# A chunked filter phase with the projection's first loads inside it: a convolution kernel on one NeuronCore

## The chip, the cores and the metric

The kernel runs on one core of a Trainium2 chip. The core has TensorE (PE in the rows: matrix products, with its own queue for weight loads, PEld), VectorE (DVE), ScalarE (ACT), GpSimd (POOL) and SyncE (SP, here only an issuer of DMAs), which run at the same time and wait for each other by semaphores. The metric is the device time of one execution in microseconds; lower is better.

## What is computed

Two blocks, each `x = x + f(groupnorm(x))`, over `x` of 32 images, 192 channels, 64 x 64 pixels, f32. The first block is windowed attention with 1 x 1 projections and 5 x 5 depthwise convolutions. The second is a 55 x 55 depthwise convolution whose filter is itself computed by a small network of two sine layers. Cut to what this case touches:

```python
def _L0_conv_ref(x, w_qk, b_qk, ..., w_v, b_v, ...):       # x is already group-normalised
    qk = conv2d(x, w_qk, b_qk, pad=0)                      # 1x1: the "projection"
    v = conv2d(x, w_v, b_v, pad=0)
    ...
def _L1_conv_ref(x, z, W1, b1, f1, W2, b2, f2, W3, deltas, shift, bias, distance_map):
    h = jnp.einsum('bchw,oc->bohw', z, W1) + b1[None, :, None, None]
    h = jnp.sin(f1 * h)
    h = jnp.einsum('bchw,oc->bohw', h, W2) + b2[None, :, None, None]
    h = jnp.sin(f2 * h)
    k = jnp.einsum('bchw,oc->bohw', h, W3)
    decay = jnp.exp(-distance_map * jnp.abs(deltas))
    k = k * (decay + shift)                                # 192 filters of 55x55
    ...                                                    # FFT convolution, + bias * x
```

## The kernel before

`program` runs six phases one after the other: `filter_phase`, `project_phase`, `depthwise_phase`, `attention_phase`, `stats1_phase`, `long_phase`. Each is a `Block`: one instruction list per engine, and a barrier over all engines between blocks, so a phase starts when the last engine of the one before has ended. Within a phase the order on each engine is that of the code, and only semaphores tie the engines together. No scheduler moves anything.

**filter_phase** computes the 192 filters of 55 x 55 = 3025 pixels and writes them to HBM as `kpad`, each in a row padded with zeros (7497 numbers, 59 to a filter row). Channels lie in two halves of 96 partitions (`KC`, `KP`); the hidden layers have 64 partitions. One PSUM bank holds 8 filter rows, 440 pixels, so a layer is seven matmuls (`rows`), the last of 385. The profile counts each such f32 matmul as two records. SP issues seven loads (the embedding `z`, the weights, `hid`, `chan`, and the distance map `dist`, broadcast to 96 partitions), and every engine waits for all seven. GpSimd clears `padded`. ScalarE makes `decay` by two exponentials. Then, for each of the two hidden layers: TensorE makes seven products (L133, L138); VectorE reads them out of PSUM into `arg` (L177) and brings the whole angle of 3025 pixels into the range of the sine in five steps (L182 to L186), each waiting for the one before through `step`; ScalarE takes the sine of all 3025 pixels (L156, L158) into `h1` or `h2`. The output layer runs half by half: seven matmuls (L146), then seven multiplies by `decay + shift` out of PSUM into `padded` (L192); the second half's matmuls reuse the banks and wait for the first half's multiplies. Two one-column additions put the bias on the filter's centre (L199). SP waits for them (`steps` at 28), stores `padded` by two DMAs (L122), and waits for their landing.

**project_phase** normalises each image and projects it. At its start SP issues the three weight loads and `mask` (L314, L315), then the loads of images 0 and 1 (L287, L289; 3 MB each, into `x_first` and `x_rest`, double buffered). The weights are read into `src`, a view of `tok[1]`, the output staging buffer. ScalarE copies the weights to high parts (L440 to L444), VectorE makes the low parts (L341, L343) and then runs `statistics` of image 0 (L371 and following, with sums across channels by TensorE, L500), normalises it and splits it; TensorE starts the loop over 32 images at L521 once VectorE has made the first low part (L408). In the loop ScalarE and VectorE copy products out of PSUM and SP stores them and loads image i + 2.

Of the kernel before, what the change touches and what calls it, by code (L numbers as in the profile page):

```python
# [30 lines left out]
KC = 2  # L31
KP = CHANNELS // KC
# [49 lines left out]

def filter_phase(nc, a, kpad):

# [4 lines left out]
    n_pix = K55 * K55  # L89
    rows = [(r, min(8, K55 - r)) for r in range(0, K55, 8)]  # L90
    with ExitStack() as ctx:
        sb = lambda n, s, d=F32: ctx.enter_context(nc.sbuf_tensor(n, s, d))
# [15 lines left out]
        ps = ctx.enter_context(nc.psum_tensor("f_ps", [P, 8, 512], F32))  # L108
        loaded, cleared, products, steps, funcs, stored = (
            sem(n) for n in ("f_loaded", "f_cleared", "f_products", "f_steps", "f_funcs", "f_stored"))  # L110
        LOADS = 7
        block = ctx.enter_context(nc.Block())

        @block.sync
# [14 lines left out]
        @block.tensor  # L129
        def _(pe):  # L130
            pe.wait_ge(loaded, 16 * LOADS)
            for i, (r, n) in enumerate(rows):
                m = pe.matmul(ps[0:HID, i, 0:n * K55], w1[:, :], z[:, r * K55:(r + n) * K55],  # L133
                              start=True, stop=True)
            m.then_inc(products, 1)
            pe.wait_ge(funcs, 3)
            for i, (r, n) in enumerate(rows):
                m = pe.matmul(ps[0:HID, i, 0:n * K55], w2[:, :], h1[:, r * K55:(r + n) * K55],  # L138
                              start=True, stop=True)
            m.then_inc(products, 1)  # L140
            pe.wait_ge(funcs, 4)
            for k in range(KC):
                if k:
                    pe.wait_ge(steps, 20)
                for i, (r, n) in enumerate(rows):
                    m = pe.matmul(ps[0:KP, i, 0:n * K55], w3[:, k * KP:(k + 1) * KP],  # L146
                                  h2[:, r * K55:(r + n) * K55], start=True, stop=True)
                m.then_inc(products, 1)

        @block.scalar  # L150
        def _(act):
            act.wait_ge(steps, 1)
            for k in range(KC):
                act.activation(decay[:, k, :], dist[:, :], ACT.Exp, scale=slope[:, k:k + 1]).then_inc(funcs, 1)
            act.wait_ge(steps, 7)
            act.activation(h1[:, :], turns[:, :], ACT.Sin).then_inc(funcs, 1)  # L156
            act.wait_ge(steps, 13)
            act.activation(h2[:, :], turns[:, :], ACT.Sin).then_inc(funcs, 1)  # L158

        @block.vector  # L160
        def _(dve):
            done = [0]

            def step(ins):

                done[0] += 1
                ins.then_inc(steps, 1)
                dve.wait_ge(steps, done[0])

            dve.wait_ge(loaded, 16 * LOADS)  # L170
            step(dve.scalar_tensor_tensor(slope[:, :], chan[:, 0, :], -1.0, chan[:, 0, :], ALU.mult, ALU.min))
            for layer in range(2):
                dve.wait_ge(products, layer + 1)
                if layer:
                    dve.wait_ge(funcs, 3)
                for i, (r, n) in enumerate(rows):
                    m = dve.tensor_scalar(arg[:, r * K55:(r + n) * K55], ps[0:HID, i, 0:n * K55],  # L177
                                          hid[:, 2 * layer:2 * layer + 1], hid[:, 2 * layer + 1:2 * layer + 2],
                                          ALU.add, ALU.mult)
                step(m)  # L180

                step(dve.tensor_scalar(turns[:, :], arg[:, :], inv2pi, magic, ALU.mult, ALU.add))  # L182
                step(dve.tensor_scalar(turns[:, :], turns[:, :], magic, None, ALU.subtract))
                step(dve.scalar_tensor_tensor(arg[:, :], turns[:, :], -c1, arg[:, :], ALU.mult, ALU.add))
                step(dve.scalar_tensor_tensor(arg[:, :], turns[:, :], -c2, arg[:, :], ALU.mult, ALU.add))
                step(dve.tensor_scalar(turns[:, :], arg[:, :], pi, -pi, ALU.min, ALU.max))  # L186
            dve.wait_ge(cleared, 1)
            for k in range(KC):
                dve.wait_ge(products, 3 + k)
                for i, (r, n) in enumerate(rows):  # L190
                    dst = view(padded[:, k, :], (HEIGHT - 1 - PAD55 + r) * U55 + MID55 - PAD55, [[U55, n], [1, K55]])
                    step(dve.scalar_tensor_tensor(  # L192
                        dst, decay[:, k, r * K55:(r + n) * K55].rearrange("p (a b) -> p a b", b=K55),
                        chan[:, 1, k:k + 1], ps[0:KP, i, 0:n * K55].rearrange("p (a b) -> p a b", b=K55),
                        ALU.add, ALU.mult))
            centre = (HEIGHT - 1) * U55 + MID55
            assert done[0] == 27, done[0]
            for k in range(KC):
                m = dve.tensor_tensor(padded[:, k, centre:centre + 1], padded[:, k, centre:centre + 1],  # L199
                                      chan[:, 2, k:k + 1], ALU.add)  # L200
            step(m)

# [9 lines left out]

def project_phase(nc, a, qkv):

# [26 lines left out]
    with ExitStack() as ctx:  # L241
        sb = lambda n, s, d=F32: ctx.enter_context(nc.sbuf_tensor(n, s, d))
        sem = lambda n: ctx.enter_context(nc.semaphore(n))
        x_first = [[sb(f"a_x_first{i}{h}", [P, PX]) for h in range(2)] for i in range(2)]
        x_rest = [sb(f"a_x_rest{i}", [P, PX]) for i in range(2)]
        first_hi = [sb(f"a_first_hi{h}", [P, PX], F32R) for h in range(2)]
# [7 lines left out]
        w_rest_lo = sb("a_w_rest_lo", [BIAS_HI + 1, QKV], F32R)  # L254
        mask = sb("a_mask", [P, 2, 2, P])
        st = sb("a_st", [P, 3, CHUNKS * 6])
# [5 lines left out]

        w_src = tok[1][:, :, :, :, :].rearrange("p g e h n -> p (g e h n)")
        src = [w_src[:, n * QKV:(n + 1) * QKV] for n in range(3)]
        w_landed, w_split, ones = sem("a_w_landed"), sem("a_w_split"), sem("a_ones")
        x_landed = [sem(f"a_x_landed{i}") for i in range(2)]
        stored = [sem(f"a_stored{i}") for i in range(2)]
# [16 lines left out]
        def _(sp):  # L284
            def load(i, par):
                for h in range(2):
                    sp.dma_start(x_first[par][h][:, :], a["x_ch"][bass.ds(i, 1), 0:P, h, :].rearrange("o c n -> (o c) n")  # L287
                                 ).then_inc(x_landed[par], 16)
                    sp.dma_start(x_rest[par][h * REST:(h + 1) * REST, :],  # L289
                                 a["x_ch"][bass.ds(i, 1), P:CHANNELS, h, :].rearrange("o c n -> (o c) n")  # L290
                                 ).then_inc(x_landed[par], 16)

# [1216 lines left out]
def program(nc, a, out, scratch):  # L1509
# [5 lines left out]
    norm = scratch("norm", [CHANNELS, 2, IMAGES])  # L1515
    filter_phase(nc, a, kpad)
    project_phase(nc, a, qkv)
    depthwise_phase(nc, a, qkv, qkc)
# [58 lines left out]
```

## Time and profile before

| | us |
|---|---|
| median of 3 runs | 13568.33 |
| lowest and highest | 13566.19, 13575.68 |
| the profiled execution, whole | 13564.17 |
| its span in the trace | 13562.5 |

In that execution TensorE is busy for 96% of the span, VectorE for 82%, ScalarE for 61%, GpSimd for 37%. The page cuts the span in 40 slices of 339 us; TensorE's tenths are 6 in the first and 8 or 9 in all others but one of 7, and the first slice holds the whole filter phase and the projection's start. The views are read from the page down: the page says which engine is short of time, the waits say who stands for whom in a stretch, and the timeline gives the order and length of single instructions there. Times in the rows are microseconds from the span's start unless marked ns.

### The profile page before, as it was taken

What the parts mean: (1) busy time and instruction counts of PE and PEld (TensorE: products, weight loads), DVE (VectorE), ACT (ScalarE), POOL (GpSimd) and SP (SyncE); (2) the same over time, 40 slices, a digit from 0 to 9 for tenths busy, and PEclk for the clock granted to TensorE, in tenths of its full rate; (3) what the DMA queues carried; (4) which work ended last, traced back from release to release, by engine and by line L of the source; (5) the groups of instructions that cost most, each with busy time, mean ns of one, the idle gap of its engine ahead of it and who ended that gap; (6) DMA issues with size and microseconds to landing.
All of it is one profiled execution on the core that took longest, in us unless ns stands there. A gap on an engine that the chain in (4) does not pass through costs nothing. (4 is left out here: it accounts for less than half of the span.)

```text
span 13562.5 us, 232173 instructions
## 1 busy us (share of the span) xinstructions
PE 13066.3 (96%) x75776; PEld 10992.0 (81%) x75776; DVE 11161.1 (82%) x14321; ACT 8262.7 (61%) x10990; POOL 4974.3 (37%) x4380
## 2 busy tenths in 40 slices
PE   6999989999998999999999999879999999999999
PEld 5999967777776777777777777579999999999999
DVE  5666657777776888888888888789999999999999
ACT  4777744444443777777777777645555555555555
POOL 1111122222222666666666666423333333333332
PEclk9999999999999999999999999989999999999999
DMA  5999888888887555555555555444444444444443
GB/s 158 258 258 255 246 271 284 276 283 278 281 289 233 131 140 138 140 138 140 139 140 140 141 141 141 113 129 116 126 128 127 114 128 128 128 114 128 128 127 88
DMA packets 1788986, 2327.31 MB, mean 172 GB/s; under 512 B 43521, under 2 KB 1544897, under 8 KB 1739073
## 3 DMA queue, kind: packets, MB, share of 16 engines
q1 hardware_dynamic: 1702658, 1839.83, 45.1%
q0 software_dynamic: 86016, 484.84, 16.2%
q14 instruction: 301, 2.47, 0.1%
q8 instruction: 11, 0.18, 0.0%
HBM read 1507.09 MB, written 817.40 MB: 171 GB/s over the span
## 5 line engine op out<-in xcount | busy, mean ns | idle before, releaser
L77 PE MATMUL e_ps<-e_xh,e_th 128*128 128x480 f32 (+7 forms) x8640 | 2947.9, 341 | 67.8 <-DVE e_xl L1460 67.1
L79 PE MATMUL e_ps<-e_xh,e_tl 128*128 128x480 f32 (+7 forms) x8640 | 2955.2, 342 | 0.0
L78 PE MATMUL e_ps<-e_xl,e_th 128*128 128x480 f32 (+7 forms) x8640 | 2948.1, 341 | 0.0
L1107 DVE TENSOR_REDUCE c_nmax<-c_ps_s 128x2 f32<-128x512 f32 x2048 | 1407.5, 687 | 762.4 <-PE c_ps_s L962 709.5
L1067 ACT ACTIVATE c_prob<-c_ps_s,c_nmax 128x256 f32<-128x256 f32 x4096 | 1716.7, 472 | 407.3 <-DVE c_nmax L1107 379.9
L1398 POOL TENSOR_TENSOR e_g<-e_t 128x3777 f32<-128x3777 f32 x192 | 1246.0, 6489 | 1430.5 <-DVE e_xl L1460 1402.9
L77 PEld LDWEIGHTS e_ps<-e_xh,e_th 128*128 128x128 f32 x8640 | 1621.7, 188 | 156.1 <-DVE e_xl L1460 71.9
L78 PEld LDWEIGHTS e_ps<-e_xl,e_th 128*128 128x128 f32 x8640 | 1623.9, 188 | 86.8
L79 PEld LDWEIGHTS e_ps<-e_xh,e_tl 128*128 128x128 f32 x8640 | 1622.2, 188 | 80.7
L1430 ACT ACTIVATE e_th<-e_g 128x1920 fp32r<-128x1920 f32 x384 | 1584.4, 4126 | 6.2 <-PE e_ps L79 4.1
L1457 DVE TENSOR_TENSOR e_tl<-e_g,e_th 128x1920 fp32r<-128x1920 f32 x384 | 1522.2, 3964 | 8.1 <-ACT e_th L1430 4.7
L77 PE MATMUL b_ps<-b_xh,b_th 128*128 128x512 f32 x3456 | 1411.4, 408 | 64.9 <-DVE b_xl L689 64.9
L674 ACT ACTIVATE b_th<-b_t 128x384 fp32r<-128x384 f32 x576 | 532.3, 924 | 1506.0 <-PE b_ps L79 1464.0
L78 PE MATMUL b_ps<-b_xl,b_th 128*128 128x512 f32 x3456 | 1410.3, 408 | 0.0
L79 PE MATMUL b_ps<-b_xh,b_tl 128*128 128x512 f32 x3456 | 1408.2, 407 | 0.0
L654 POOL DMA_DIRECT2D b_t<-in_w x1152 | 595.0, 517 | 1946.2 <-DVE b_tl L686 1842.4
L970 PEld LDWEIGHTS c_ps_p<-c_ident,c_prob 128*128 128x128 f32 x8192 | 1018.1, 140 | 282.1 <-issue 0.9
L970 PE MATMUL c_ps_p<-c_ident,c_prob 128*128 128x128 f32 x8192 | 1225.3, 272 | 0.0
L1430 ACT ACTIVATE e_th<-e_t 128x1920 fp32r<-128x1920 f32 x192 | 782.6, 4076 | 716.9 <-PE e_ps L79 666.8
L467 ACT ACTIVATE a_tok<-a_ps 128x576 f32<-128x576 f32 x832 | 954.9, 1190 | 394.6 <-PE a_ps L525 370.4
L903 POOL TENSOR_TENSOR c_x1t<-c_attn,c_rcx 128x384 f32<-128x384 f32 x512 | 624.4, 1219 | 1433.6 <-DVE c_attn L1134 1428.2
L986 PE MATMUL c_ps_w<-c_probT,c_v 128*64 128x256 f32 x8192 | 1110.0, 392 | 0.6 <-issue 0.3
(151 smaller groups left out, 27644.0 us busy)
## 6 DMA issues: line engine op xcount, KB each, us to landing
e_t<-kpad POOLq DMA_DIRECT2D x384, 944.8 KB, 10.6
b_t<-in_w POOLq DMA_DIRECT2D x1152, 96.0 KB, 6.0
q<-a_tok SPq DMA_DIRECT2D x32, 3072.0 KB, 17.0
k<-a_tok SPq DMA_DIRECT2D x64, 1536.0 KB, 10.1
v<-a_tok SPq DMA_DIRECT2D x32, 3072.0 KB, 20.0
b_raw_v<-v SPq DMA_DIRECT2D x24, 4096.0 KB, 30.3
b_raw_q<-q SPq DMA_DIRECT2D x24, 4096.0 KB, 18.4
b_raw_k<-k SPq DMA_DIRECT2D x24, 4096.0 KB, 32.0
```

The costliest lines, as they stand in the source:

```text
L77: pe.matmul(out, w_hi, x_hi, start=start, stop=False)
L78: pe.matmul(out, w_hi, x_lo, start=False, stop=False)
L79: return pe.matmul(out, w_lo, x_hi, start=False, stop=stop)
L467: act.activation(place(k), product(k), ACT.Copy).then_inc(prod_free[slot(k)], 1)
L903: pool.tensor_tensor(pair(x1t[h][:, :], w % HW), attn[w % 2][:, :].rearrange("p (b h d) -> p b h d", b=2, h=HEADS), pair(rcx[h][:, 0, :], ...
L970: m = pe.transpose(ps_p[:, u % 2, e * TOKENS + kb * P:e * TOKENS + (kb + 1) * P], prob[:, u, e, kb * P:(kb + 1) * P], ident[:, :])
L986: m = pe.matmul(ps_w[HP * e:HP * (e + 1), 0:TOKENS], vs[p][:, kb, 2 * two + e, :], probT[two][:, e, kb, :, :].rearrange("p b t -> p (b t)" ...
L1067: act.activation(prob[:, h, b, :], ps_s[:, h % 2, b * TOKENS:(b + 1) * TOKENS], ACT.Exp, bias=nmax[:, h, b:b + 1]).then_inc(expd, 1)
L1107: dve.tensor_reduce(nmax[:, h, :], ps_s[:, h % 2, :].rearrange("p (b t) -> p b t", b=2), AX.X, ALU.max, negate=True).then_inc(maxed, 1)
L1398: pool.tensor_tensor(g[:, :], t[p][:, 0:TL55 - PW], t[p][:, PW:TL55], ALU.subtract).then_inc(g_made, 1)
L1430: act.activation(taps(th[s][:, :]), matrices(p, s), ACT.Copy).then_inc(hi, 1)
L1457: dve.tensor_tensor(taps(tl[s][:, :]), matrices(j % 2, s), taps(th[s][:, :].bitcast(F32)), ALU.subtract).then_inc(lo, 1)
```

## The change

`filter_phase` is cut into the seven chunks of rows all the way through. `arg` and `turns` become two small buffers each of one chunk; `h1`, `h2`, `decay` and `padded` stay whole. A list `order` gives the sequence of (layer, chunk) for TensorE and VectorE alike: all seven chunks of layer 0, two of layer 1, and then, in turn, the two output halves of chunk r (layers 2 and 3) and chunk r + 2 of layer 1. Hidden and output products have a ring of four PSUM banks each. Every engine waits for single chunks. The multiplies into `padded` no longer wait for each other. The centre correction comes right behind its own chunk (`CENTRE`, the fourth). SP stores the zero borders when GpSimd has cleared `padded`, and each chunk's rows when its two halves are made, 18 DMAs for two.

`project_phase` now calls `filter_phase` after reserving the buffers of image 0, a new `w_src` (no longer a view of `tok[1]`) and `mask`, and hands it `ahead`, which issues the loads of image 0, of the weights and of the mask on SP's queue behind the filter's own seven loads and ahead of its stores. Only image 1's load stands at the projection's start. All buffers allocated later move to other SBUF addresses. The loop is the same.

```diff
+def load_image(sp, a, i, x_first, x_rest, x_landed):
+    rest = CHANNELS - P
+    for h in range(2):
+        sp.dma_start(x_first[h][:, :], a["x_ch"][bass.ds(i, 1), 0:P, h, :].rearrange("o c n -> (o c) n")
+                     ).then_inc(x_landed, 16)
...
-def filter_phase(nc, a, kpad):
+def filter_phase(nc, a, kpad, ahead):
...
+    order = [(0, r) for r in range(R)] + [(1, 0), (1, 1)]
+    for r in range(R):
+        order += [(2, r), (3, r)] + ([(1, r + 2)] if r + 2 < R else [])
+    RING = 4
...
-        arg = sb("f_arg", [HID, n_pix])
-        turns = sb("f_turns", [HID, n_pix])
+        arg = [sb(f"f_arg{i}", [HID, FULL]) for i in range(2)]
+        turns = [sb(f"f_turns{i}", [HID, FULL]) for i in range(2)]
...
-            sp.wait_ge(steps, 28)
-            for k in range(KC):
-                sp.dma_start(kpad[k * KP:(k + 1) * KP, :], padded[:, k, :]).then_inc(stored, 16)
-            sp.wait_ge(stored, 16 * KC)
+            ahead(sp)
+
+            def store(n0, n1):
+                for k in range(KC):
+                    sp.dma_start(kpad[k * KP:(k + 1) * KP, n0:n1], padded[:, k, n0:n1]).then_inc(stored, 16)
+
+            sp.wait_ge(cleared, 1)
+            store(0, top * U55)
+            store((top + K55) * U55, LEN55)
+            for i, (r, n) in enumerate(rows):
+                sp.wait_ge(made, made_to(i))
+                store((top + r) * U55, (top + r + n) * U55)
+            sp.wait_ge(stored, 16 * KC * (R + 2))
...
+            for layer, r in order:
+                if layer < 2:
+                    i = hidden.index((layer, r))
+                    if i >= RING:
+                        pe.wait_ge(hid_taken, i - RING + 1)
+                else:
+                    i = outer.index((layer, r))
+                    if i >= RING:
+                        pe.wait_ge(made, outer_taken(i - RING))
+                if layer == 1:
+                    pe.wait_ge(sines, hidden.index((0, r)) + 1)
+                elif layer >= 2:
+                    pe.wait_ge(sines, hidden.index((1, r)) + 1)
...
+                pe.matmul(bank(layer, r), w, x[:, px(r)], start=True, stop=True).then_inc(products, 1)
...
+            for i, (layer, r) in enumerate(hidden):
+                act.wait_ge(args, i + 1)
+                act.activation((h1, h2)[layer][:, px(r)], turns[i % 2][:, 0:wide(r)], ACT.Sin).then_inc(sines, 1)
...
+            def angles(layer, r):
...
+                dve.wait_ge(hid_taken, i + 1)
+                if i >= 2:
+                    dve.wait_ge(sines, i - 1)
+                step(dve.tensor_scalar(tu, ar, inv2pi, magic, ALU.mult, ALU.add))
+                step(dve.tensor_scalar(tu, tu, magic, None, ALU.subtract))
+                step(dve.scalar_tensor_tensor(ar, tu, -c1, ar, ALU.mult, ALU.add))
+                step(dve.scalar_tensor_tensor(ar, tu, -c2, ar, ALU.mult, ALU.add))
+                dve.tensor_scalar(tu, ar, pi, -pi, ALU.min, ALU.max).then_inc(args, 1)
...
-def project_phase(nc, a, qkv):
+def project_phase(nc, a, qkv, kpad):
...
+        def ahead(sp):
+            load_image(sp, a, 0, x_first0, x_rest0, x_landed[0])
+            for n, w in enumerate(("w_first", "w_rest", "w_bias")):
+                sp.dma_start(src[n], a[w]).then_inc(w_landed, 16)
+            sp.dma_start(mask[:, :, :, :], a["mask"]).then_inc(w_landed, 16)
+
+        filter_phase(nc, a, kpad, ahead)
...
-            for n, w in enumerate(("w_first", "w_rest", "w_bias")):
-                sp.dma_start(src[n], a[w]).then_inc(w_landed, 16)
-            sp.dma_start(mask[:, :, :, :], a["mask"]).then_inc(w_landed, 16)
-            for par in range(2):
-                load(par, par)
+            load(1, 1)
```

VectorE, in the middle of the filter phase, before: a layer's angles are made whole, then the multiplies follow half by half (`f_arg`, `f_turns` are the angle and its whole turns, `f_ps` the products in PSUM, `f_padded` the filters).

```order
L182 TENSOR_SCALAR f_turns<-f_arg 64x3025 [waits f_steps]
L183 TENSOR_SCALAR f_turns<-f_turns 64x3025 [waits f_steps]
L184 SCALAR_TENSOR_TENSOR f_arg<-f_turns,f_arg 64x3025 [waits f_steps]
L185 SCALAR_TENSOR_TENSOR f_arg<-f_turns,f_arg 64x3025 [waits f_steps]
L186 TENSOR_SCALAR f_turns<-f_arg 64x3025 [waits f_steps]
L192 SCALAR_TENSOR_TENSOR f_padded<-f_decay,f_chan,f_ps 96x8x55 [waits f_products,f_cleared,f_steps]
L192 SCALAR_TENSOR_TENSOR f_padded<-f_decay,f_chan,f_ps 96x8x55 [waits f_steps] x5
L192 SCALAR_TENSOR_TENSOR f_padded<-f_decay,f_chan,f_ps 96x7x55 [waits f_steps]
```

The same place after, one round of the second part: the angle steps of one chunk of layer 1, then the two multiplies of an earlier chunk.

```order
L221 TENSOR_SCALAR f_arg<-f_ps,f_hid 64x440 [waits f_products]
L226 TENSOR_SCALAR f_turns<-f_arg 64x440 [waits f_sines,f_hid_taken]
L227 TENSOR_SCALAR f_turns<-f_turns 64x440 [waits f_steps]
L228 SCALAR_TENSOR_TENSOR f_arg<-f_turns,f_arg 64x440 [waits f_steps]
L229 SCALAR_TENSOR_TENSOR f_arg<-f_turns,f_arg 64x440 [waits f_steps]
L230 TENSOR_SCALAR f_turns<-f_arg 64x440 [waits f_steps]
L236 SCALAR_TENSOR_TENSOR f_padded<-f_decay,f_chan,f_ps 96x8x55 [waits f_products] x2
```

The five whole steps have become five for each of seven chunks, and the multiplies stand between them.

TensorE, from the end of layer 0 on, after: products of the output halves (96 rows) stand between those of layer 1 (64 rows), one wait for a sine and a free bank each, where before each group of seven had one wait.

```order
L196 MATMUL f_ps<-f_z,f_w 64x385 [waits f_hid_taken]
L196 MATMUL f_ps<-f_h,f_w 64x440 [waits f_sines,f_hid_taken] x2
L196 MATMUL f_ps<-f_h,f_w 96x440 [waits f_sines] x2
L196 MATMUL f_ps<-f_h,f_w 64x440 [waits f_sines,f_hid_taken]
L196 MATMUL f_ps<-f_h,f_w 96x440 [waits f_sines] x2
```

And before, where the end of layer 1 meets the output layer:

```order
L138 MATMUL f_ps<-f_h,f_w 64x440 [waits f_funcs]
L138 MATMUL f_ps<-f_h,f_w 64x440 x5
L138 MATMUL f_ps<-f_h,f_w 64x385
L146 MATMUL f_ps<-f_h,f_w 96x440 [waits f_funcs]
L146 MATMUL f_ps<-f_h,f_w 96x440 x5
```

What moved is that a product waits for one chunk's sine and not for a layer's.

SP's queue, from the last filter load on, before:

```order
L119 DMA f_dist<-in_dist 96x3025
L122 DMA kpad<-f_padded 96x7497 x2
L91 UNCONDITIONAL_BRANCH
L283 UNCONDITIONAL_BRANCH
L314 DMA a_tok<-in_w_first 128x576
```

After, the same place:

```order
L155 DMA f_dist<-in_dist 96x3025
L86 DMA a_x_first<-in_x_ch 128x2048
L88 DMA a_x_rest<-in_x_ch 64x2048
...
L309 DMA a_w_src<-in_w_first 128x576
...
L310 DMA a_mask<-in_mask 128x512
L160 DMA kpad<-f_padded 96x2124 [waits f_cleared]
...
L160 DMA kpad<-f_padded 96x472 [waits f_made]
```

The eight loads of image 0, the weights and the mask have come in front of every store, and the stores have become many.

## Rows read from the trace of the kernel before

**Rows 1.** The page: its head and the busy time of TensorE.

```profile
span 13562.5 us, 232173 instructions
...
PE 13066.3 (96%) x75776; PEld 10992.0 (81%) x75776; DVE 11161.1 (82%) x14321; ACT 8262.7 (61%) x10990; POOL 4974.3 (37%) x4380
```

**Rows 2.** Waits, 0 to 175: engine, line, waited for: total, times, longest.

```profile
PE a_ps_sums L500 <- DVE a_t L366: 58.1, 2, 56.3
```

**Rows 3.** Timeline, filter phase: start, length, engine, line, work, idle time before.

```profile
11.30 10.34 PE L133 MATMUL f_ps<-f_z,f_w 32*64 32x440 f32 x14 [11.30 <-DMA f_dist<-in_dist]
...
17.01 1.28 ACT L156 ACT_TABLE_LOAD   x1
...
21.77 4.53 DVE L177 TENSOR_SCALAR f_arg<-f_ps,f_hid 64x440 f32<-64x440 f32 x7 [10.33 <-PE f_ps L133]
26.33 1.73 DVE L182 TENSOR_SCALAR f_turns<-f_arg 64x3025 f32<-64x3025 f32 x1
...
29.86 3.30 DVE L184 SCALAR_TENSOR_TENSOR f_arg<-f_turns,f_arg 64x3025 f32<-64x3025 f32 x1
...
38.30 2.73 ACT L156 ACTIVATE f_h<-f_turns 64x3025 f32<-64x3025 f32 x1 [20.00 <-DVE f_turns L186]
...
81.36 4.83 DVE L192 SCALAR_TENSOR_TENSOR f_padded<-f_decay,f_chan,f_ps 96x440 f32<-96x440 f32 x7 [13.36 <-PE f_ps L146]
...
101.63 0.23 DVE L199 TENSOR_TENSOR f_padded<-f_padded,f_chan 96x1 f32<-96x1 f32 x2
...
126.47 0.37 SPq L314 DMA_DIRECT2D a_tok<-in_w_first  x1
```

**Rows 4.** The DMAs that write kpad, 0 to 175.

```profile
L122 SPq DMA_DIRECT2D kpad<-f_padded x2: 337/382/428, 101.9 to 102.3; - x2
...
DMA to landing us min/median/max: 15.1/19.5/23.8
```

**Rows 5.** Timeline, the projection's start.

```profile
132.99 0.68 ACT L440 ACTIVATE a_w_hi<-a_tok 128x576 fp32r<-128x576 f32 x1 [62.22 <-DMA a_mask<-in_mask]
...
135.53 0.75 DVE L343 TENSOR_TENSOR a_w_rest_lo<-a_tok,a_w_rest_lo 97x576 fp32r<-97x576 f32 x1
...
145.35 4.84 DVE L371 BATCH_NORM_STATS2 a_st<-a_x_first 128x6 f32<-128x512 f32 x8 [9.08 <-DMA a_x_rest<-in_x_ch]
...
170.25 0.60 PE L521 MATMUL a_ps<-a_w_hi,a_first_hi 128*128 128x288 f32 x1 [11.79 <-DVE a_first_lo L408]
```

**Rows 6.** Timeline: tiny instructions of ScalarE and VectorE.

```profile
158.95 0.20 ACT L450 ACTIVATE a_t<-a_var 128x2 f32<-128x2 f32 x1 [20.66 <-DVE a_var L389]
...
159.85 0.17 DVE L208 TENSOR_SCALAR a_t<-a_t 128x2 f32<-128x2 f32 x1
...
160.25 0.16 DVE L393 SCALAR_TENSOR_TENSOR a_shift<-a_mean,a_rstd 128x2 f32<-128x2 f32 x1
```

**Rows 7.** Groups by shape, 0 to 175: count, busy us, mean ns, idle before.

```profile
L177 DVE TENSOR_SCALAR f_arg<-f_ps,f_hid 64x440 f32<-64x440 f32 x12 | 7.9, 719 | 23.6 <-PE f_ps L138 13.3 <-PE f_ps L133 10.3
```

**Rows 8.** DMA issues, 0 to 200: count, KB each, median us to landing.

```profile
f_dist<-in_dist SPq DMA_DIRECT2D x1, 1134.4 KB, 6.9
...
a_tok<-in_w_first SPq DMA_DIRECT2D x1, 288.0 KB, 3.1
...
f_w<-in_w3t SPq DMA_DIRECT2D x1, 48.0 KB, 2.6
```

**Rows 9.** Windows: busy us (count) of PE, PEld, DVE, ACT, POOL; clock, DMA, GB/s.

```profile
175.00:1700.00 1525.00, 1434.42 (x10457) 1399.17 (x10456) 973.79 (x1335) 1147.53 (x967) 246.25 (x63) 0.99 0.89 253
```

**Rows 10.** Timeline of TensorE in the loop's start.

```profile
172.81 0.44 PE L521 MATMUL a_ps<-a_w_hi,a_first_hi 128*128 128x288 f32 x1
173.05 0.44 PE L522 MATMUL a_ps<-a_w_lo,a_first_hi 128*128 128x288 f32 x1
...
173.82 0.29 PE L521 MATMUL a_ps<-a_w_hi,a_first_hi 128*128 128x288 f32 x1
173.96 0.29 PE L522 MATMUL a_ps<-a_w_lo,a_first_hi 128*128 128x288 f32 x1
```

More of the change, by code:

```diff
@@ L90, in filter_phase @@
     rows = [(r, min(8, K55 - r)) for r in range(0, K55, 8)]
+    R = len(rows)
+    FULL = 8 * K55
+    px = lambda r: slice(rows[r][0] * K55, (rows[r][0] + rows[r][1]) * K55)
+    wide = lambda r: rows[r][1] * K55
+    order = [(0, r) for r in range(R)] + [(1, 0), (1, 1)]
+    for r in range(R):
+        order += [(2, r), (3, r)] + ([(1, r + 2)] if r + 2 < R else [])
+    RING = 4
+    CENTRE = next(i for i, (r, n) in enumerate(rows) if r <= PAD55 < r + n)
+    place_of = {lr: i for i, lr in enumerate(order)}
+    hidden = [lr for lr in order if lr[0] < 2]
+    outer = [lr for lr in order if lr[0] >= 2]
+    top = HEIGHT - 1 - PAD55
     with ExitStack() as ctx:
@@ L131, in _ @@
             pe.wait_ge(loaded, 16 * LOADS)
[L132 to L148, printed above, removed]
+            for layer, r in order:
+                if layer < 2:
+                    i = hidden.index((layer, r))
[9 more added lines that the diff above has]
+                    pe.wait_ge(sines, hidden.index((1, r)) + 1)
+                if layer == 0:
+                    w, x = w1[:, :], z
+                elif layer == 1:
+                    w, x = w2[:, :], h1
+                else:
+                    w, x = w3[:, (layer - 2) * KP:(layer - 1) * KP], h2
+                pe.matmul(bank(layer, r), w, x[:, px(r)], start=True, stop=True).then_inc(products, 1)
@@ L150, in _ @@
         @block.scalar
         def _(act):
-            act.wait_ge(steps, 1)
+            act.wait_ge(sloped, 1)
             for k in range(KC):
[L154 to L158, printed above, removed]
+                act.activation(decay[:, k, :], dist[:, :], ACT.Exp, scale=slope[:, k:k + 1]).then_inc(decayed, 1)
@@ L168, in step @@
                 dve.wait_ge(steps, done[0])
-            dve.wait_ge(loaded, 16 * LOADS)
[L171 to L201, printed above, removed]
+            def angles(layer, r):
+                i = hidden.index((layer, r))
+                ar, tu = arg[i % 2][:, 0:wide(r)], turns[i % 2][:, 0:wide(r)]
+                dve.wait_ge(products, place_of[layer, r] + 1)
+                dve.tensor_scalar(ar, bank(layer, r), hid[:, 2 * layer:2 * layer + 1],
+                                  hid[:, 2 * layer + 1:2 * layer + 2], ALU.add, ALU.mult).then_inc(hid_taken, 1)
+                dve.wait_ge(hid_taken, i + 1)
[6 more added lines that the diff above has]
+                dve.tensor_scalar(tu, ar, pi, -pi, ALU.min, ALU.max).then_inc(args, 1)
@@ new lines, in filters @@
+            def filters(k, r):
+                r0, n = rows[r]
+                dve.wait_ge(products, place_of[2 + k, r] + 1)
+                dst = view(padded[:, k, :], (top + r0) * U55 + MID55 - PAD55, [[U55, n], [1, K55]])
+                dve.scalar_tensor_tensor(
+                    dst, decay[:, k, px(r)].rearrange("p (a b) -> p a b", b=K55), chan[:, 1, k:k + 1],
+                    bank(2 + k, r).rearrange("p (a b) -> p a b", b=K55), ALU.add, ALU.mult).then_inc(made, 1)
+            dve.wait_ge(loaded, 16 * LOADS)
@@ new lines, in _ @@
+            dve.scalar_tensor_tensor(slope[:, :], chan[:, 0, :], -1.0, chan[:, 0, :], ALU.mult, ALU.min).then_inc(sloped, 1)
+            for layer, r in order:
+                if layer < 2:
+                    angles(layer, r)
+                else:
+                    if (layer, r) == (2, 0):
+                        dve.wait_ge(cleared, 1)
+                        dve.wait_ge(decayed, KC)
+                    filters(layer - 2, r)
+                if (layer, r) == (3, CENTRE):
+                    centre = (HEIGHT - 1) * U55 + MID55
+                    dve.wait_ge(made, made_to(r) - 2)
+                    for k in range(KC):
+                        dve.tensor_tensor(padded[:, k, centre:centre + 1], padded[:, k, centre:centre + 1],
+                                          chan[:, 2, k:k + 1], ALU.add).then_inc(made, 1)
@@ L261, in project_phase @@
         sums = lambda o: ps_sums[:, o:o + 1]
[L263 to L266, printed above, removed]
+        w_split, ones = sem("a_w_split"), sem("a_ones")
         stored = [sem(f"a_stored{i}") for i in range(2)]
```

36 lines of the change are left out of this document (22 added, 14 removed).

## The prediction, made before the changed kernel was run

> **What bounds the kernel now.** The page first: TensorE is busy for 13066 of 13562.5 us [rows 1], so what matters is where it is not. The waits of the first 175 us show it: TensorE stands 58.1 us before the group sums of the projection's first image, nearly all in one wait [rows 2], and ScalarE 62.2 us for the projection's weights and mask [rows 5]. Behind that lies the filter phase, read next in order of time [rows 3]. It is a relay: one engine works on all 3025 pixels while the others stand. TensorE makes 14 passes over seven chunks from 11.30, VectorE takes over at 21.77, ScalarE has one long sine at 38.30, the same again for the second layer, then the two output halves, whose centre correction ends at 101.86. Two stores of the whole filter follow; the second, issued at 102.3, lands 23.8 us later [rows 4], and the next phase's first load is issued at 126.47 [rows 3]. Nothing else runs in those 24.6 us. In the projection the statistics begin at 145.35, when the image has landed, and the first matmul of the loop at 170.25 [rows 5]. From there on the work is the same in both kernels. So everything the change can win lies between 11.30 and 170.25, and it counts in full, since the six phases follow one another with a barrier between them and no work of the loop can start before 170.25 now.
>
> **Part 1, the filter in chunks of 440 pixels.** The number of TensorE passes stays. VectorE's five steps per layer become five steps per chunk, 70 instructions for 10. Their price for 440 columns comes from two rows each, the 3025-column one [rows 3] and a tiny one [rows 6]: tensor_scalar 1.73 us against 0.17, so 0.17 + 440 x 0.516 ns = 0.40; scalar_tensor_tensor 3.30 against 0.16, so 0.62. Between two dependent steps lie 0.03 us (the last chunk's read ends at 21.77 + 4.53 = 26.30, the next step starts at 26.33). The read out of PSUM is 0.72 us for this very shape [rows 7]; its pitch without a wait is 4.53/7 = 0.65, so an instruction that isn't waited for hides 0.07. One angle chunk is thus 0.72 + 0.03 + 2 x 0.43 + 2 x 0.65 + 0.40 - 0.07 = 3.24 us, say 3.22; the last one, 385 columns, 2.96. A filter multiply took 4.83/7 = 0.69 with its wait; now without it, 0.62. ScalarE's sine of 440 is 0.20 + 440 x 0.834 ns = 0.57 (2.73 for 3025, 0.20 for 2) [rows 3, 6].
>
> VectorE then does 14 angle chunks and 14 multiplies, about 54 us, and is the engine that sets the pace. A TensorE chunk is 10.34/7 = 1.47 us (two records of 0.735). Walking the new order: the first product is there at 11.30 + 1.47 + 0.13 = 12.9. ScalarE's table for the sine is in at 18.3 [rows 3], before VectorE needs the first sine at about 20. Layer 0 ends at 12.9 + 6 x 3.22 + 2.96 = 35.2, two chunks of layer 1 at 41.6, two multiplies at 42.85. The product of the next angle chunk stands behind two others that wait for the sine of 39.0, so it comes at 39.05 + 3 x 1.47 + 0.13 = 43.6: VectorE waits 0.75 us. After that a round is 3.22 + 1.24 = 4.46 us on VectorE and 4.41 on TensorE, so VectorE stays the bound by a hair. Four rounds and 0.35 for the centre correction: 61.8. The last angle chunk ends at 64.75, its sine at 65.3, then two matmuls of 385 columns, 2.6 us, which nothing covers any more, and a last multiply: **68.65**. In the profile of before this point is 101.86.
>
> Here a rule of the Trainium skill speaks against the change (VectorE: DVE Perf Modes, the section on the TRN2 errata): each instruction that reads SBUF pays a fixed latency, so tile to at least 512 elements. The 0.17 and 0.03 us above are that price in the rows: the 60 added instructions cost some 12 us of VectorE time. With the page's fixed term of 58 cycles, 0.06 us, it would be an estimated 4 us, and the phase would end some 8 us earlier. The tiny rows are this trace's own, so 0.17 stands.
>
> **Part 2, stores chunk by chunk.** The zero borders go out from about 13.5, when GpSimd's memset is done, behind the loads ahead of them; rows of a chunk follow when made. In the old trace 96 x 7497 x 4 bytes twice, 5.76 MB, went in 24.2 us, 238 GB/s. A chunk of rows is 96 x 472 x 4 x 2 = 363 KB, 1.5 us at that rate, against a round of 4.46. So only the last pair is left uncovered: SP sees the last multiply 0.03 later, its second DMA is issued 0.4 after that [rows 4], and it lands in between 2.6 us (48 KB) and 3.1 us (288 KB) [rows 8]; for 159 KB I take 2.9. Last landing 72.0, and 0.4 for the block's end as now (126.1 to 126.47): the next phase starts at **72.4** for 126.47, **54.1 us** less. Writes of 1.9 KB runs do not occur in this phase's trace; the bounds are 2.3 us for the tail and, at half the old rate, 1.5 us more.
>
> **Part 3, the first image, the weights and the mask ahead.** They are issued by SP right behind the seven filter loads, 4192 KB, 17 us at the loop's 253 GB/s [rows 9], landed by about 30, before SP's first chunk store at 42.9. SP's border stores stand behind them, and nobody waits for those. At the new phase's start ScalarE begins its weight copies after 0.2 us instead of 6.5; VectorE waits for the second of them and has made both low parts 3.3 us later (132.99 to 136.28), and goes straight into the statistics, since the image has landed: the 9.08 us of idle time in front of them go [rows 5]. From the statistics to the loop's first matmul are 24.9 us and unchanged. So 0.2 + 3.3 + 24.9 = 28.4 us for 43.8: **15.4 us**. Image 1 is now loaded at the phase's start and has some 26 us before VectorE turns to it, 3 MB take 12. GpSimd's memset of the ones rows, 3.5 us, is still covered.
>
> **Sum.** 54.1 + 15.4 = 69.5 us; the first loop matmul at 100.8 for 170.25. Against the profiled execution, 13564.17 us, this gives 13494.7; that execution is 4.2 us below the median, 13568.33, so **13499** for the median.
>
> **Rivals.**
> (a) TensorE leaves its lower clock level. In the loop's start the step between records of 288 columns falls from 0.24 us to 0.14 [rows 10], that is from 0.83 ns a column, 1.2 GHz, towards 2.4 GHz. The filter's records stand at 0.735 us for 440 columns, 1.67 ns a column, two columns' time of the lower level, from the first to the last of a burst of 10.3 us [rows 3]: I read them as cold throughout. In the new order TensorE is busy almost without gap from 39 to 64. If it rises, the wait of 0.75, half the first product's time and half of the last two matmuls go: 2.8 us, 13496.
> (b) The loads ahead hold up the filter's own. The distance load takes 6.9 us to land and starts everything [rows 8]. If the 4192 KB share the engines with it instead of following, it lands up to 17 us later: 13516 at most. Against it: it is ahead of them in the same queue.
> (c) Small-run stores are slow. It decides from 363 KB / 4.46 us = 81 GB/s down; at 40 GB/s the seven chunks take 9 us each and the end is some 28 us later, 13527.
> (d) The 15.4 us are handed back: the loop keeps DMA busy at 0.89 [rows 9], and if transfers set its pace, an earlier first matmul only waits for later stores. Then 54 us stay, 13514. Against it: TensorE is busy 94% there, and images 0 and 1 lie in memory before the first matmul in both kernels.
> (e) Slower: the projection's loop pays. Its buffers move in SBUF, image 0's away from the others, and image 1's load starts at another distance from the stores. An image takes about 49 us, 32 of them; 2.2 us more for each eat the whole gain, from 3.0 us (13568 - 69.5 + 96 = 13595) on the kernel is slower. Instructions and their order in the loop are unchanged, and no row shows a cost by address.
>
> **How the numbers follow.** Chances: forecast 0.70, (a) 0.08, (b) 0.07, (c) 0.05, (d) 0.06, (e) 0.04. The forecast's own width: 0.05 us wrong on each of the 97 VectorE steps is 5 us, the store tail 1.5, the runs shown differ by 9.5. So 13485 to 13520 holds the forecast, (a), (d) and most of (b). About 0.2%, 27 us, is what a measurement of this kernel can tell from no change: only part of (c) and (e) come within it, 0.03, and half of (e) beyond, 0.02.
>
> **What would show it.** An angle chunk of 3.2 us on VectorE, a wait of under 1 us before the third chunk of layer 1, the last multiply near 68.6, the last store landing near 72, the first loop matmul near 101, and afterwards the same distances as before up to the end. Wrong would be: the distance load landing after 12, waits of VectorE on TensorE in every round, gaps between dependent VectorE steps over 0.1 us, or a loop that has grown.

## The result, and the profile after

The changed kernel takes 13479.40 us (median of 6 runs, 13474.52 to 13490.38), the kernel before 13570.78 (6 runs, 13566.19 to 13581.48): a ratio of 0.9933, 95% interval 0.9920 to 0.9946. That is 91 us less where 69.5 were forecast, and the time lies below the forecast range. The profiled executions differ by 89.7 us of span.

The page of the changed kernel, its head, busy times and the DMA row for instructions (packets, MB, share):

```profile
span 13472.8 us, 232286 instructions
...
PE 13061.5 (97%) x75776; PEld 10990.9 (82%) x75776; DVE 11177.2 (83%) x14381; ACT 8256.9 (61%) x11002; POOL 4973.9 (37%) x4380
...
q14 instruction: 310, 2.54, 0.1%
```

The filter phase and the projection's start, in the timeline (start, length, engine, line), for [rows 3, 5]:

```profile
11.57 10.44 PE L196 MATMUL f_ps<-f_z,f_w 32*64 32x440 f32 x14 [11.57 <-DMA f_dist<-in_dist]
...
13.33 0.73 DVE L221 TENSOR_SCALAR f_arg<-f_ps,f_hid 64x440 f32<-64x440 f32 x1 [1.63 <-PE f_ps L196]
...
14.10 0.38 DVE L226 TENSOR_SCALAR f_turns<-f_arg 64x440 f32<-64x440 f32 x1
...
14.93 0.61 DVE L228 SCALAR_TENSOR_TENSOR f_arg<-f_turns,f_arg 64x440 f32<-64x440 f32 x1
...
18.57 0.57 ACT L205 ACTIVATE f_h<-f_turns 64x440 f32<-64x440 f32 x1
...
39.25 27.20 PE L196 MATMUL f_ps<-f_h,f_w 64*96 64x440 f32 x34 [10.70 <-ACT f_h L205]
...
44.18 0.73 DVE L221 TENSOR_SCALAR f_arg<-f_ps,f_hid 64x440 f32<-64x440 f32 x1 [0.98 <-PE f_ps L196]
...
49.01 0.73 DVE L221 TENSOR_SCALAR f_arg<-f_ps,f_hid 64x440 f32<-64x440 f32 x1 [0.40 <-PE f_ps L196]
...
69.91 0.61 DVE L236 SCALAR_TENSOR_TENSOR f_padded<-f_decay,f_chan,f_ps 96x385 f32<-96x385 f32 x1 [0.67 <-PE f_ps L196]
73.47 0.36 SPq L86 DMA_DIRECT2D a_x_first<-in_x_ch  x1
73.49 0.68 ACT L496 ACTIVATE a_w_hi<-a_w_src 128x576 fp32r<-128x576 f32 x1 [6.61 <-PEq L116]
...
76.69 4.83 DVE L427 BATCH_NORM_STATS2 a_st<-a_x_first 128x6 f32<-128x512 f32 x8
```

One-chunk steps run as worked out: 0.38 and 0.61 us with 0.03 between them, 0.73 for the read of PSUM, 0.57 for the sine. VectorE's last multiply ends at 70.52 (forecast 68.65), the projection begins at 73.47 (72.4), the statistics directly behind the weights at 76.69, and the first matmul of the loop stands at 101.6 (100.8). The stores of kpad, for [rows 4], and the groups of TensorE's filter matmuls by shape (count, busy us, mean ns; a record overlaps the next one, so the step between records, and not this mean, is the price of one):

```profile
L160 SPq DMA_DIRECT2D kpad<-f_padded x18: 316/426/429, 13.5 to 70.9; - x18
...
DMA to landing us min/median/max: 2.0/2.3/17.8
```

```profile
L196 PE MATMUL f_ps<-f_h,f_w 64*96 64x440 f32 x24 | 19.5, 963 | 10.7 <-ACT f_h L205 10.7
...
L196 PE MATMUL f_ps<-f_z,f_w 32*64 32x440 f32 x12 | 9.1, 941 | 11.6 <-DMA f_dist<-in_dist 11.6
```

So the part that was worked out brought 68.6 us of the 69.5 forecast, and 21.1 us came from where nothing was expected. The stages, from the first and last TensorE records of each phase's product tile (us):

| stage | before | after | less |
|---|---|---|---|
| first matmul of the projection's loop | 170.2 | 101.6 | 68.6 |
| that loop, first to last matmul | 1564.2 | 1569.9 | -5.7 |
| depthwise phase, first to last matmul | 2553.2 | 2538.0 | 15.2 |
| attention, first to last score matmul | 4373.6 | 4371.5 | 2.1 |
| long convolution, first to last matmul | 4662.5 | 4658.1 | 4.4 |
| the gaps between these phases and the tail | 238.8 | 233.7 | 5.1 |

The depthwise phase's code did not change. What it shows is VectorE standing at `b_tl` with nothing recorded that it waits for ("issue"), ten times, once at each jump back of its loop. Before, then after (idle in us, times):

```profile
  issue: 26.9, 10
```

```profile
  issue: 18.9, 10
```

One such jump, in VectorE's timeline, before and after:

```profile
2199.67 1.41 DVE L708 SCALAR_TENSOR_TENSOR b_raw_k<-b_ps,b_bias,b_raw_v 128x512 f32<-128x512 f32 x2 [1.08 <-PE b_ps L79]
2203.74 0.82 DVE L686 TENSOR_TENSOR b_tl<-b_t,b_th 128x384 fp32r<-128x384 f32 x1 [2.67 <-issue]
```

```profile
2133.87 1.41 DVE L764 SCALAR_TENSOR_TENSOR b_raw_k<-b_ps,b_bias,b_raw_v 128x512 f32<-128x512 f32 x2 [1.08 <-PE b_ps L79]
2137.19 0.86 DVE L742 TENSOR_TENSOR b_tl<-b_t,b_th 128x384 fp32r<-128x384 f32 x1 [1.91 <-issue]
```

TensorE has to wait behind it, 1.84 us before and 1.12 after at these two jumps:

```profile
2205.75 0.51 PE L77 MATMUL b_ps<-b_xh,b_th 128*128 128x512 f32 x1 [1.84 <-DVE b_xl L689]
```

```profile
2139.24 0.51 PE L77 MATMUL b_ps<-b_xh,b_th 128*128 128x512 f32 x1 [1.12 <-DVE b_xl L745]
```

Before, TensorE's granted clock also falls to the lower of its two levels for a short stretch behind four of the jumps; after, behind none. One of them in the windows of before (busy us of PE, PEld, DVE, ACT, POOL, then the clock):

```profile
2415.00:2425.00 10.00, 8.26 (x29) 6.10 (x28) 5.68 (x7) 2.37 (x3) 2.06 (x4) 0.83 0.51 185
2425.00:2435.00 10.00, 10.00 (x43) 7.82 (x42) 7.89 (x11) 4.99 (x6) 2.06 (x4) 1.00 0.98 336
```

### The profile page after: what moved, and what is told of

The parts are those of the page before. It is cut to its first block and busy times, and to the rows that moved or that the text cites. A ratio compares the mean times of both kernels' runs of the same rounds, so it can differ in the third digit from the quotient of the medians.

```text
span 13472.8 us, 232286 instructions
## 1 busy us (share of the span) xinstructions
PE 13061.5 (97%) x75776; PEld 10990.9 (82%) x75776; DVE 11177.2 (83%) x14381; ACT 8256.9 (61%) x11002; POOL 4973.9 (37%) x4380
## 3 DMA queue, kind: packets, MB, share of 16 engines
q14 instruction: 310, 2.54, 0.1%
```

## The experiments

Theory P: the unforecast part comes from where VectorE's instructions lie, which sets what a jump back costs. Rival L: it comes from the early loads or the buffers' new places. A second question is which of the stages repeat at all.

**1. The chunks alone** (x_chunks). `ahead` does nothing, and the loads stand at the projection's start.

```diff
-        filter_phase(nc, a, kpad, ahead)
+        filter_phase(nc, a, kpad, lambda sp: None)
...
+            for n, w in enumerate(("w_first", "w_rest", "w_bias")):
+                sp.dma_start(src[n], a[w]).then_inc(w_landed, 16)
+            sp.dma_start(mask[:, :, :, :], a["mask"]).then_inc(w_landed, 16)
+            load(0, 0)
             load(1, 1)
```

> The chunked filter alone: image 0, weights and mask are loaded at the projection's start again, as before. Both theories expect the next phase to begin at about 73.4 us as in the changed kernel and the loop's first matmul 15.4 us later than there, at 117. Theory P (the rest of the gain comes from where VectorE's code lies, which moves the time that its jump back in the depthwise loop takes, and from the clock dips that follow such gaps): the depthwise phase stays at about 2538 us from its first to its last matmul, as in the changed kernel, since VectorE's code is that kernel's; total about 13495. Rival L (the early loads or the buffers' new places make the later phases faster): the depthwise phase goes back towards 2553, total about 13510.

Measured: 13496.27 us (before, beside it, 13569.93), ratio 0.9949 (0.9932 to 0.9965). Loop start at 118.6, 51.6 us less than before and 1.6 later than expected. Depthwise 2539.9, with this row for its jumps:

```profile
  issue: 19.5, 10
```

**2. The early loads alone** (x_ahead): `filter_phase` of before with `ahead(sp)` in front of its wait for `steps`; the projection as changed.

```diff
             for dst, src in (...):
                 sp.dma_start(dst, src).then_inc(loaded, 16)
+            ahead(sp)
             sp.wait_ge(steps, 28)
```

> The early loads alone, with the filter's code of before. First loop matmul 15.4 us earlier than before, at about 154.8. Theory P: VectorE's code lies where it lay before, so the depthwise phase takes about 2553 us and its ten jumps back wait about 2.7 us each; total about 13555. Rival L: depthwise at about 2538, total about 13535.

Measured: 13551.29 us against 13569.93, ratio 0.9988 (0.9978 to 0.9997). Loop start at 154.6, 15.6 us less; depthwise 2558.5. The early loads and new buffers do not shorten it: L falls.

```profile
  issue: 28.7, 10
```

**3. Only VectorE's code moved** (b_pad64): the kernel before with 64 one-element memsets where VectorE has nothing to do.

```diff
+        junk = sb("f_junk", [1, 64])
...
+            for q in range(64):
+                dve.memset(junk[:, q:q + 1], 0.0)
             dve.wait_ge(loaded, 16 * LOADS)
```

> The kernel before with 64 one-element memsets in front of VectorE's first wait, where it stands idle until 11.3 us; nothing else. Theory P: they cost nothing themselves, but move VectorE's code by about as much as the change did, so the jump back in the depthwise loop waits 1.9 us in place of 2.7 and the phase takes 2535 to 2545 us; total 13550 to 13560. Rival L: nothing changes, depthwise 2553, total 13571.

Measured: 13551.80 us against 13569.93, ratio 0.9987 (0.9977 to 0.9996): 18 us for instructions that compute nothing. The memsets take 1.9 us and end long before the loads land; depthwise takes 2539.6 us. VectorE's timeline at the start, and the jumps:

```profile
0.95 1.75 DVE L172 MEMSET f_junk<- 1x1 f32 x61 [0.95 <-PEq L1573]
...
11.32 0.16 DVE L174 SCALAR_TENSOR_TENSOR f_slope<-f_chan 96x2 f32<-96x2 f32 x1 [8.10 <-DMA f_dist<-in_dist]
```

```profile
  issue: 18.4, 10
```

**4. The same 64 memsets on the changed kernel** (a_pad64).

> The changed kernel with the same 64 memsets on VectorE ahead of its first wait. Theory P: the time of the jumps back in VectorE's loops moves again, either way, by 0.5 us or more each in at least one of the phases, and the total by up to 15 us. Rival L: depthwise 2538 and total 13479 as in the changed kernel.

Measured: 13496.45 us, 17 more than the changed kernel's 13479.40; loop start 101.4 as there, depthwise 2551.9. The gain that padding gives the one kernel it takes from the other.

```profile
  issue: 28.4, 10
```

**5. The changed kernel once more** (a_again).

> The changed kernel once more, to see what repeats from execution to execution. If the number of half-clock windows follows from where the code lies, the projection's loop again has 9 of them and takes 1569 to 1570 us, and the depthwise phase none, with 2538 us; if it is chance, the loop's count lies anywhere from 4 to 10 and its length from 1561 to 1571. The ten jumps back of VectorE in the depthwise loop wait 18.9 us in all again.

Measured: 13476.81 us, ratio 0.9933 (0.9916 to 0.9949). Depthwise 2540.1, jumps 18.1: they repeat. The projection's loop does not: 1572.9 us with 11 stretches at the lower clock, where the first execution had 1569.9 with 9. That is a little outside the 4 to 10 expected of chance.

**6. The kernel before once more** (b_again).

> The kernel before once more, for the same question. From placement: 6 half-clock windows in the projection's loop, 1564 us, and 4 in the depthwise phase, 2553 us. From chance: other counts. The ten jumps back wait 26.9 us in all again.

Measured, one execution: 13571.14 us; depthwise 2552.4, jumps 26.7, four stretches; but the loop 1572.7 us with 11, for 1564.2 with 6 in [rows 9]'s execution. The loop's count is chance, the depthwise phase's length is the kernel's.

**7. Half the padding on the changed kernel** (a_pad32: 32 memsets).

> The changed kernel with 32 memsets ahead of VectorE's first wait in place of 64. VectorE's jumps back waited 27 to 29 us in all in the depthwise loop at offsets 0 (before) and about 125 (changed, padded by 64), and 18 to 20 us at about 62. If the pattern is a period of 128 instructions, about 93 lies between: 18 to 29 us, depthwise 2538 to 2553, total 13478 to 13497. The rival, that padding itself costs 17 us, expects half of that, 13488, with depthwise unchanged against the changed kernel.

Measured: 13487.54 us (13481.09 to 13493.51), depthwise 2541.1, jumps 19.7. The padded place is a good one for this phase, and padding costs nothing in it. The median stands 11 us above a_again all the same, though the two ranges overlap by 2 us. It lies where the rival in the expectation, padding that costs by itself, put it: 13488, with the depthwise phase unchanged. Against that rival stand experiment 3, where padding makes the kernel 18 us faster, and experiment 4, where 12 to 14 of the 17 us lie in the depthwise phase. What the 11 us are was not settled; in the profiled execution, the fastest of the four, attention takes 4377.9 us for 4369.9, and b_again shows 4379.2 without any padding.

**8. ScalarE's code moved instead** (b_act64): 64 one-element copies on ScalarE, after its exponentials.

```diff
+        junk = sb("f_junk", [1, 64])
...
+            for q in range(64):
+                act.activation(junk[:, q:q + 1], dist[0:1, 0:1], ACT.Copy)
             act.wait_ge(steps, 7)
```

> The kernel before with 64 one-element copies on ScalarE in its idle stretch between the exponentials (17.0) and the first sine (38.3), about 13 us of work that nobody waits for. If the depthwise phase depends on where VectorE's own code lies, it stays at 2552 to 2558 us and VectorE's ten jumps back at 27 to 29 us; the total stays at 13570. If any lengthening of the program does it (a place in memory shared by all engines), it goes to 2540 as with 64 memsets on VectorE, and the total to 13552.

Measured: 13563.02 us against 13563.45, ratio 0.9997 (0.9988 to 1.0007). Depthwise 2555.2, and nine jumps at 2.7 us each, as before. It is VectorE's own stream that counts, not the program's length. Nor is it the buffer `junk`, which this version has too.

```profile
  issue: 24.7, 9
```

**9. Twice the memsets on the kernel before** (b_pad128).

> The kernel before with 128 memsets ahead of VectorE's first wait (about 9 us of the 10 it stands there). With a period of 128 instructions VectorE's jumps back wait 27 to 29 us again and the depthwise phase takes 2552 to 2558 us, total 13565 to 13575. Without a period, or if more padding means less, it stays near 2540 and 13552 as with 64.

Measured: 13562.02 us against 13563.45, ratio 0.9998 (0.9988 to 1.0008); depthwise 2553.0. With 128 instructions the old price is back.

```profile
  issue: 26.8, 10
```

**10. 96 memsets on the kernel before** (b_pad96).

> The kernel before with 96 memsets. The changed kernel with 32, at about offset 93, had 19.7 us in its ten jumps and a depthwise phase of 2541.1. If the offset of VectorE's code alone decides, this one has 19 to 21 us and 2540 to 2542.

Measured, one execution: 13545.79 us; depthwise 2539.9, jumps 19.9, as expected. Its loop had 3 stretches at the lower clock and took 1559.1.

**11. A version meant to beat both** (x_mix).

```diff
-    order = [(0, r) for r in range(R)] + [(1, 0), (1, 1)]
-    for r in range(R):
-        order += [(2, r), (3, r)] + ([(1, r + 2)] if r + 2 < R else [])
+    order = []
+    for r in range(R + 2):
+        order += [(0, r)] if r < R else []
+        order += [(1, r - 1)] if 0 <= r - 1 < R else []
+        order += [(2, r - 2), (3, r - 2)] if r >= 2 else []
...
+                act.activation(arg[i % 2][:, 0:wide(r)], bank(layer, r), ACT.Identity,
+                               bias=bf[:, layer:layer + 1], scale=hid[:, 2 * layer + 1:2 * layer + 2]
+                               ).then_inc(taken_act, 1)
```

> A version meant to be faster than both: the layers follow each other one chunk apart from the start (layer 0 of chunk r, layer 1 of r - 1, output of r - 2), and from the fourth chunk on ScalarE reads the products out of PSUM in place of VectorE. In the changed kernel VectorE's last multiply ends at 70.5, with 4 us of waits for TensorE in the second part and 0.72 us of PSUM reading in each of 14 chunks. Without most of both it should end at 60 to 63 and the loop's first matmul come at 92 to 95 in place of 101.6. If TensorE sets the pace instead (1.6 us a matmul, four in a round, 6.4 us), it ends near 62. Total 8 to 10 us below the changed kernel, apart from what moving VectorE's code by some ten instructions does (up to 17 us either way by the padded kernels).

Measured: 13475.69 us (13463.84 to 13480.26) beside a_again's 13476.81. In the profile the last multiply ends at 62.8 and the loop starts at 94.0, 7.4 us before a_again's 101.4. TensorE sets the pace there: from 27 to 62 it is busy 33.69 of 35 us. (The clock of 1.00 in the row below says nothing: this trace's record of the granted clock begins only at 97.3 us.)

```profile
62.17 0.61 DVE L260 SCALAR_TENSOR_TENSOR f_padded<-f_decay,f_chan,f_ps 96x385 f32<-96x385 f32 x1 [0.67 <-PE f_ps L206]
65.88 0.36 SPq L86 DMA_DIRECT2D a_x_first<-in_x_ch  x1
```

```profile
27.00:62.00 35.00, 33.69 (x44) 8.38 (x42) 30.09 (x64) 11.39 (x19) 0.00 (x0) 1.00 0.31 106
```

The 7 us are real where they arise, but in the medians 1 us shows where 8 to 10 were expected. It is no slower; that it is faster than the changed kernel was not measured.

The profiled executions side by side (us; VectorE's jump idle over ten jumps, nine in b_act64; "low" counts the stretches at the lower clock in the trace's record of the granted clock, loop / depthwise):

| run | VectorE code moved by | loop start | loop | low | depthwise | jumps | long conv. |
|---|---|---|---|---|---|---|---|
| before | 0 | 170.2 | 1564.2 | 6 / 4 | 2553.2 | 26.9 | 4662.5 |
| b_again | 0 | 169.5 | 1572.7 | 11 / 4 | 2552.4 | 26.7 | 4661.1 |
| x_ahead | 0 | 154.6 | 1563.0 | 5 / 6 | 2558.5 | 28.7 | 4662.0 |
| b_act64 | 0 | 171.4 | 1576.3 | 13 / 4 | 2555.2 | 24.7 | 4661.7 |
| b_pad128 | 128 | 172.6 | 1563.7 | 6 / 3 | 2553.0 | 26.8 | 4662.5 |
| b_pad64 | 64 | 173.3 | 1569.6 | 9 / 0 | 2539.6 | 18.4 | 4658.6 |
| b_pad96 | 96 | 170.7 | 1559.1 | 3 / 0 | 2539.9 | 19.9 | 4658.8 |
| after | the change | 101.6 | 1569.9 | 9 / 0 | 2538.0 | 18.9 | 4658.1 |
| a_again | the change | 101.4 | 1572.9 | 11 / 0 | 2540.1 | 18.1 | 4658.2 |
| x_chunks | the change | 118.6 | 1569.4 | 9 / 0 | 2539.9 | 19.5 | 4658.7 |
| a_pad32 | the change + 32 | 101.3 | 1566.6 | 7 / 0 | 2541.1 | 19.7 | 4658.3 |
| a_pad64 | the change + 64 | 101.4 | 1568.3 | 8 / 3 | 2551.9 | 28.4 | 4658.6 |
| x_mix | another version | 94.0 | 1563.1 | 5 / 0 | 2540.5 | 20.6 | 4659.0 |

The trace's DMA view of the depthwise phase separates the same runs. Its queue q14, marked "instruction", has 67 or 68 transfers in that phase in the six runs with the long jumps and 57 to 59 in the seven with the short ones. That is one more for each pass of VectorE's loop: from the first jump to the second it has 6 before (2199.8 to 2412.4) and 5 after (2134.0 to 2345.3). The whole phase before, 1781.0 to 4334.2, and after, 1715.1 to 4253.1 (packets, MB, share):

```profile
q14 instruction: 67, 0.55, 0.1%
```

```profile
q14 instruction: 58, 0.48, 0.1%
```

## Why the prediction was wrong

**What held.** The critical stretch, the relay of engines, the share of the stores and of the image's landing were read rightly. The filter and its stores were forecast at 54.1 us, the early loads at 15.4. Alone they brought 51.6 and 15.6; together they brought 68.6, 53.0 of it at the projection's start (126.47 to 73.47). The duration of each chunk step came out within 0.02 us.

**A term mis-sized in part 1.** TensorE's 1.47 us a chunk was taken from a burst in which one weight matrix serves seven products. In the mixed order 34 records from 39.25 take 27.20 us, 0.80 each, 1.60 a chunk. The weight loads of one round show where the loss lies:

```profile
48.90 0.39 PEld L196 LDWEIGHTS f_ps<-f_h,f_w 64*96 64x96 f32 x2 [1.37 <-DVE f_padded L236]
49.74 0.28 PEld L196 LDWEIGHTS f_ps<-f_h,f_w 64*96 64x96 f32 x1 [0.45 <-issue]
50.47 0.28 PEld L196 LDWEIGHTS f_ps<-f_h,f_w 64*96 64x96 f32 x1 [0.45 <-issue]
52.07 0.28 PEld L196 LDWEIGHTS f_ps<-f_h,f_w 64*64 64x64 f32 x2 [1.32 <-issue]
```

The second half's matrix, another one of the same shape, is loaded at 49.74, beside the first half's last record, and the next load follows 0.73 behind it, as in the burst. At a change of layer (48.90 and 52.07) the load is not made beside the record before it. The six records of a round take 4.83 us (44.07 to 48.90 from load to load) where six of 0.735 take 4.41. So a new matrix alone costs nothing here, and a change of layer does; whether by the shape of the weights or by something else was not tested. A round on TensorE is then 4.8 us, not 4.41, and TensorE, not VectorE, sets the pace of the second part: VectorE waits 0.40 in a round (49.01 after the multiplies' end at 48.60), and the last multiply comes 1.9 us later than forecast. The step "VectorE stays the bound by a hair" was wrong. The price of small instructions, 0.17 and 0.03, was right. Here the row and the rule of the Trainium skill (VectorE: DVE Perf Modes, the section on the TRN2 errata) can be weighed again: a fixed cost per instruction exists, and the steps at 0.38 us follow the rows' 0.17, while an estimate from the page's 58 cycles, 0.06 + 220/0.96 ns, gives 0.29. The same section says that its 58 comes out too short and gives about 150 cycles as measured; the estimate from that, (150 + 220)/0.96 ns, is 0.385 us, and the trace's 0.38 agrees.

**The tail was over-sized.** The pair of last stores and the block's end took 2.95 us from the last multiply (70.52 to 73.47) for 3.75 forecast, since a 155 KB piece of 1.7 KB runs lands in about 2.1 us, less than the 2.6 of a 48 KB load. This gave back 0.8. Rival (c), slow small stores, did not occur.

**The step that failed the range.** "From there on the work is the same in both kernels": the work is, its time is not. The sum has no term for the later phases, and they gave some 20 us. Sixty VectorE instructions more in front move the loops behind them, and the depthwise phase got 15.2 us shorter. Experiments 3, 4, 8 and 9 show that this is the placement of VectorE's own instructions. In the kernels with the short jumps each pass of that loop needs one instruction transfer less. As for the padding, 64 instructions that do nothing give the gain to the kernel before (2553.2 to 2539.6) and take it from the changed one (2538.0 to 2551.9), 128 bring nothing, and 64 on ScalarE bring nothing. The 15.2 us are made of 8.0 in the ten jumps (26.9 to 18.9) and about 7 in TensorE's four stretches at the lower clock, which come only behind the longer waits (behind 24 of the 60 long jumps in the table's runs, and behind none of the 70 short ones): its busy time in the phase falls by 7.5 us, 2534.4 to 2526.9 in windows over it, for the same 10366 and 10367 records. The long convolution's 3 to 4 us go the same way (4661.1 to 4662.5 in the five runs at the top of the table, 4658.1 to 4659.0 in all others), except that a_pad64 has the short form with the long jumps; where the 4 us sit in that loop was not found.

**Rivals.** (a), TensorE at its higher level, did not come, as far as the durations tell: the 34 records take 0.80 us each, and none of the steps is near half of the burst's 0.735. The record of the granted clock begins only at 107.9 us in this trace and cannot say it directly. (b): the distance load landed at 11.5 for 11.3. (d) and (e) spoke of the projection's loop. It was 5.7 us longer in the profiled execution, yet both kernels show 1564 to 1573, and its length follows the count of stretches at the lower clock, 1559.1 with 3 to 1576.3 with 13, 1.7 us each. No effect of the change can be seen in it, and x_ahead, which starts the loop 15.6 us earlier, has 1563.0: the early start is not handed back. The term missing among the rivals was one for placement, of some 20 us either way.

**The sum again.** 68.6 to the loop's start, 13 to 15 in the depthwise phase, 3 to 4 in the long convolution: 85 to 88 of the 91 us of the medians. The rest is within what the loop and attention vary between executions of one kernel (attention 4373.6 and 4379.2 in the two of before).

## What to carry to other kernels

A phase that waits on a relay of engines can be timed to a few per cent from rows of single instructions, if the rows come from the same mixture: a burst within one layer is not the price of products that alternate between layers. Any edit that changes the number of an engine's instructions moves the code of all its later loops. For VectorE that alone was worth 18 us here, for ScalarE nothing; before a gain of that size is credited to an idea, pad the old kernel with idle instructions to the same offset and compare. Effects of chance and of placement are told apart by comparing stages, not totals, over several profiled executions.

## What was unexpected of the hardware

VectorE stood 2.7 us at each jump back of a loop body of several hundred instructions, or 1.9, by placement alone, and 128 instructions more restored the first. The trace counts 301 instruction transfers of 2.47 MB before and 310 of 2.54 MB after, 8.2 KB each. Over the whole program their number does not sort the runs (310 in b_pad64, 292 in b_pad96, with nearly equal jumps):

```profile
q14 instruction: 310, 2.54, 0.1%
```

```profile
q14 instruction: 292, 2.39, 0.1%
```

In the depthwise phase alone it does, by one transfer a pass, as shown above. In each of the 13 runs every one of the ten jumps has exactly one such transfer within the time that VectorE stands. At the first jump of before, 2199.8 to 2203.6:

```profile
q14 instruction: 1, 0.01, 0.6%
```

It starts 1.4 to 3.0 us behind the branch at the long jumps and 1.0 to 1.7 us behind it at the short ones. In both cases VectorE goes on 1.3 to 1.6 us after the transfer has ended. The loop's last branch, which is not taken, holds VectorE for 0.1 us.

The Trainium skill (Runtime: NRT & Kernel Launch, "Instruction fetch mechanics") says that a branch whose target is not among the pages held forces a fetch before execution goes on; the transfer in the stall of every taken jump agrees with that. It gives blocks of 16 KiB, 256 instructions; the 8.2 KB per transfer and the return of the old price after 128 instructions point to half of that here. That VectorE waits for this transfer is read from the order in time and from the counts; why it starts later when the pass needs one transfer more was not found.
